# Two constant bf16 matmuls behind each step of a recurrence, in its first half

**Profiler page.** The page is one execution under the profiler, slowest core; times in us unless marked ns, Lnnn a source line. Parts: engine busy times, 40 slices in busy tenths (PEclk is TensorE's granted clock), DMA queues, the critical chain, the costliest instruction groups (busy, mean ns, idle before and its releaser), DMA issues. The chain is left out here.

```text
span 1302.1 us, 12164 instructions
## 1 busy us (share of the span) xinstructions
PE 867.5 (67%) x4498; PEld 536.9 (41%) x4498; DVE 546.3 (42%) x828; ACT 450.8 (35%) x1547; POOL 228.4 (18%) x130
## 2 busy tenths in 40 slices
PE   3807776776757765635555555558899999555985
PEld 1302222222213331323333333337788888334753
DVE  5589999999994553440000000011100001007763
ACT  3435444444432442123333333332222222335542
POOL 2374555555551000020000000000000000001300
PEclk9957888888888557555555555555555555555995
DMA  2020000000000000010000000000000000000000
GB/s 57 5 44 1 0 1 0 1 0 1 0 0 4 1 1 18 8 53 1 1 1 1 1 1 1 1 1 1 1 1 1 1 1 1 1 1 0 1 9 19
DMA packets 9573, 7.72 MB, mean 6 GB/s; under 512 B 7154, under 2 KB 8066, under 8 KB 9224
## 3 DMA queue, kind: packets, MB, share of 16 engines
q1 hardware_dynamic: 9512, 6.93, 2.2%
HBM read 5.09 MB, written 0.26 MB: 4 GB/s over the span
## 5 line engine op out<-in xcount | busy, mean ns | idle before, releaser
L797 PE MATMUL L2p_z<-L2yx,L2v 64*32 64x2 f32 x2048 | 269.5, 199 | 192.6 <-ACT L2yx L807 186.7
L807 ACT ACTIVATE L2yx<-L2p_z 32x2 f32<-32x2 f32 x1024 | 165.2, 161 | 425.9 <-PE L2p_z L797 425.9
L797 PEld LDWEIGHTS L2p_z<-L2yx,L2v 64*32 64x32 f32 x2048 | 181.6, 136 | 276.6 <-ACT L2yx L807 250.3
L566 DVE TENSOR_TENSOR_SCAN hs<-d_a,d_bu 128x1024 f32<-128x1024 f32 x64 | 217.8, 3405 | 0.0
L579 POOL TENSOR_TENSOR hc<-hs,cb 128x1024 f32<-128x1024 f32 x64 | 152.8, 2388 | 142.8 <-DVE hs L566 140.5
L527 PE MATMUL p_y<-hc,ident 128*128 128x512 f32 x256 | 150.8, 721 | 15.0 <-DVE y_seq L551 9.2
L698 DVE COPY xn<-L2yx 32x512 f32<-32x512 f32 x2 | 0.8, 418 | 332.4 <-ACT L2yx L807 264.1
L540 ACT ACTIVATE d_a<-step,decay 128x1016 f32<-128x1016 f32 x64 | 73.1, 1142 | 154.0 <-DVE hs L566 153.4
L1366 PE MATMUL atp_q<-kk,q 128*128 128x32 f32 x384 | 122.0, 412 | 0.0
L1504 POOL COPY xo<-xn 64x256 f32<-64x256 f32 (+1 forms) x6 | 4.0, 693 | 592.5 <-DVE xn L157 592.5
L1366 PEld LDWEIGHTS atp_q<-kk,q 128*128 128x128 f32 x384 | 96.0, 310 | 3.1
(11 more groups left out here) (387 smaller groups left out, 923.6 us busy)
## 6 DMA issues: line engine op xcount, KB each, us to landing
y_seq<-in_pick SPq DMA_DIRECT2D x1, 768.0 KB
b_parts<-part SPq DMA_DIRECT2D x3, 256.0 KB, 3.6
c_parts<-part SPq DMA_DIRECT2D x3, 256.0 KB, 4.4
pos<-in_pos SPq DMA_DIRECT2D x1, 512.0 KB, 3.7
ao<-in_at_o SPq DMA_DIRECT2D x1, 512.0 KB, 3.9
L1w<-in_L_w SPq DMA_DIRECT2D x1, 297.0 KB
L3w<-in_L_w SPq DMA_DIRECT2D x1, 297.0 KB
x_tok<-in_x SPq DMA_DIRECT2D x2, 128.0 KB, 2.9
```

The costliest lines, as they stand in the source:

```text
L566: dve.tensor_tensor_scan(hs[:, v % RING], d_a[:, v % 2], d_bu[:, v % RING], 0.0, ALU.mult, ALU.add).then_inc(sig["scanned"], 1)
L797: pe.matmul(p_z[0:C, t % 2, 0:NB], v[:, 0:C], yx[:, NB * t:NB * (t + 1)], start=True, stop=True).then_inc(s("preact"), 1)
L807: act.activation(yx[0:C, NB * (t + 1):NB * (t + 2)], p_z[0:C, t % 2, 0:NB], ACT.Sigmoid).then_inc(s("state"), 1)
```

**Timings so far.**

| what | value |
|---|---|
| time before, median of 3 runs | 1303.97 us (1303.22 to 1304.68) |
| span of the profiled execution | 1302.1 us |
| TensorE matmul busy | 867.5 us, 67% |
| TensorE weight load busy | 536.9 us, 41% |
| VectorE busy | 546.3 us, 42% |
| ScalarE busy | 450.8 us, 35% |
| first and last matmul of the 1024 steps | 579.1 and 1174.0 us |

**Computes.**

```python
def _L2_ffn_ref(x, W, V, gamma, beta):
    Wx = jnp.einsum('bti,hi->bth', x, W)
    ...                                   # Wx is normalised over batch and time
    Vt = V.T
    def step(yt, wx_t):
        yt = jax.nn.sigmoid(wx_t + yt @ Vt)
        return (yt, yt)
    y0 = jnp.zeros((B, H), dtype=Wx.dtype)
    _, ys = jax.lax.scan(step, y0, jnp.swapaxes(Wx, 0, 1))   # 1024 steps, B = 2, H = 32
    return jnp.swapaxes(ys, 0, 1)
```

**Patch.** A constant bf16 tile `filler` of 128 x 640 elements is set to 0.5 by GpSimd in the block before the steps. Behind each of the steps 0 to 516 TensorE issues two matmuls of 128 x 128 constant weights by 384 constant columns, whose result nobody reads. They write bank 1 of `p_z`; the steps themselves, which alternated between banks 0 and 1, now alternate between the two halves of bank 0. Steps from 517 on are followed by the next layer's matmuls as before.

```diff
+            if not swept:
+                filler = sb(tag + "filler", [128, 128 + BANK], BF16, stack=st)
...
                         pool.memset(yx[0:C, 0:NB * T], 0.0)
+                        if not swept:
+                            pool.memset(filler[:], 0.5).then_inc(s("filler"), 1)
...
                     HALF, ROOTS = T // 2, T // 2 + 24
+                    FILL = 384
+                    p_step = p_z[0:C, 0].rearrange("p (h n) -> p h n", h=2)
...
                             others = first.pe(pe)
+                            pe.wait_ge(s("filler"), 1)
                             for t in range(T):
                                 if t:
                                     pe.wait_ge(s("state"), t)
-                                pe.matmul(p_z[0:C, t % 2, 0:NB], v[:, 0:C], yx[:, NB * t:NB * (t + 1)], start=True, stop=True).then_inc(s("preact"), 1)
-                                if t > HALF + 4:
+                                pe.matmul(p_step[:, t % 2, 0:NB], v[:, 0:C], yx[:, NB * t:NB * (t + 1)], start=True, stop=True).then_inc(s("preact"), 1)
+                                if t <= HALF + 4:
+                                    for _ in range(2):
+                                        pe.matmul(p_z[:, 1, 0:FILL], filler[:, 0:128], filler[:, 128:128 + FILL], start=True, stop=True)
+                                else:
                                     next(others, None)
...
-                                act.activation(yx[0:C, NB * (t + 1):NB * (t + 2)], p_z[0:C, t % 2, 0:NB], ACT.Sigmoid).then_inc(s("state"), 1)
+                                act.activation(yx[0:C, NB * (t + 1):NB * (t + 2)], p_step[:, t % 2, 0:NB], ACT.Sigmoid).then_inc(s("state"), 1)
```

**Predicted.** A serial TensorE-sigmoid chain, 0.51 us a step, was taken to bound the layer's first half; at the raised clock about 0.46, so 0.05 x 517 = 26 us less, with warm-up costing 1 to 3 us: 1279 us, range 1259 to 1301.

**Effect.** The kernel now needs 17.1% more time.

The kernel became slower: 1528.06 us (1526.88 to 1530.12) against 1304.33, a ratio of 1.1715, 95% interval 1.1699 to 1.1732. That is 223.7 us more.

The account below looks back on a forecast made before the run.

Parts of the forecast that it names:

- The step that failed: In the last recurrent layer's first half, two added matmuls per step lift TensorE's clock to 1.0 within a few microseconds.
- the strongest way to the other side: Clock stays at 0.5: fillers take 0.69 us, a step 0.95, kernel about 1531 us; slower overall had chance 0.17.
- The second step that failed: At the raised clock, the longer of TensorE's occupancy and the chain sets each of 517 steps: about 0.46 us.
- The columns: Price of a filler's 384 columns at granted clock 1.00: about 0.17 us, two fillers 0.35 us.
- The step's own passes: TensorE's two small f32 passes per step: an estimated 0.10 to 0.13 us at the doubled clock, in place of 0.26.
- The milder rival: Filler with exposed weight reload makes a step 0.53 us even at full clock, about 1314 us; slower overall had 0.17.
- The chain's gain: The serial TensorE-sigmoid chain by itself shrinks by an estimated 0.05 to 0.10 us a step, to 0.41 to 0.46.
- The second half: Steps after the fillers stop: their short matmuls lose the raised clock again, so no gain was counted there.

**Why the prediction was wrong.**

- **The step that failed: the fillers (the two constant matmuls behind each step) would lift the clock to 1.0 within a few microseconds.** They did not. TensorE stood at the 1.2 GHz level (granted clock 0.50) through all 517 steps, although the profile shows it 100% busy, and each step waited for the fillers ahead of it in TensorE's queue: 0.20 us of its own passes plus 0.75 us of fillers, 0.95 us in place of 0.515. Times 517 that is the whole loss of 224 us. The prediction named this case as the strongest way to the other side, with 0.95 us and 1531 us; measured were 0.948 and 1528.06. What it described is what happened, and the prediction had given a slower kernel a chance of 0.17. That the size agreed so closely is in part luck: it added 0.26 us for the step's passes and 0.69 for the fillers, where 0.20 and 0.75 were measured, and the two errors of 0.06 cancel. The 0.26 is the time for which the profile shows the passes as busy; the fillers' own start comes 0.20 us after the step's.
- **What showed that the clock was the larger part.** With 24 dense matmuls ahead of the first step and the same fillers, the clock was 1.00 through all 517 steps and the kernel took 1346.97 us: 181 us less than the change, the burst's own 7 us included. With normally distributed numbers in the filler it stayed at 0.50 and 1526.99 us, so the constant data was not it. With four fillers a step the clock did rise, during the fourth step, and the kernel took 1508.06 us, less than with two.
- **The argument behind the failed step.** The prediction saw 100% busy stretches at 0.50 and concluded that long moving operands would do what short ones did not. It took the clock of a stretch with dense 512-column matmuls for that of a stream in which fillers alternate with the step's own short passes. In these runs two fillers a step held a clock that was up but did not raise one that was down, and one filler a step did not even hold it. What precisely the chip weighs was not isolated and stays open.
- **The second step that failed: at the raised clock a step would take 0.46 us.** It took 0.58, so the change would have lost some 34 us (0.065 x 517) even at 1.00. The columns were sized right (0.17 us a filler; measured 0.163). Missing was a further 0.10 us once per step. In the trace it lies between the last filler and the next step's weight load, 0.26 us in place of the 0.163 from one filler to the next; it is as long as a weight load (97 ns for the filler's, 106 ns for the step's), but whether it is one was not isolated. The step's own passes took 0.15 us, not 0.10 to 0.13. The milder rival, a step of 0.53 us from an exposed reload of the filler's weights, expected such a term but also put it too small.
- **The chain's gain was put a little too large.** The prediction had 0.41 to 0.46 us for the chain at the raised clock; it took 0.47, both in the first ten steps of a kernel with the burst and one filler of 384 columns a step, and in steps without any filler, right after the fillers of the burst kernel had ended and before its clock fell. Doubling the clock took only 0.04 us off TensorE's part, 0.30 to 0.26, as the sigmoid's 0.16 us and the hand-over did not change. All there was to gain is 0.045 x 517 = 23 us.
- **What was right.** The second half got nothing: in the kernel with the burst the clock was back at 0.50 once the fillers had ended, and the second half took 328.5 us after the change as before. That the cost is occupancy is shown by the opposite case: with one filler of 128 columns, which ends before the state is back, the kernel took 1303.18 us beside 1304.54.

A warning stood in the trace of the kernel before. The prediction rested on one stretch in which 512-column matmuls ran at 1.00; a few microseconds later the same kind of work, 100% busy too, ran at 0.50 (first TensorE's matmuls from 205.20 us on, then two windows with PE's busy time first and PEclk third from the end):

```profile
205.20 2.86 PE L527 MATMUL p_y<-hc,ident 128*128 128x512 f32 x4
...
206.00:207.00 1.00, 1.00 (x3) 0.34 (x1) 1.00 (x1) 0.00 (x0) 0.00 (x0) 0.50 0.00 0
207.00:208.00 1.00, 1.00 (x3) 0.30 (x2) 1.00 (x2) 0.77 (x1) 0.73 (x1) 0.50 0.00 0
```

So already there, long moving operands and a full busy share did not by themselves say at which level a stretch would run.

The Trainium skill ("TensorE: Matmul & The Clock Gate", What's actually happening) states that the array is throttled by default, that activity releases it, and that the gate knows only half and full rate. The traces agree on the two rates, 0.50 and 1.00, with other values only in windows in which it changed. The same section has a sustained busy stretch lead to 2.4 GHz. The burst of dense matmuls did so; but 490 us of steps and fillers that the profile shows as 100% busy stayed at 0.50, and the measurement decides: a PE column at 100% is by itself no evidence that the clock will rise.

**What to carry to other kernels.**

Work that is put into an engine's idle gap must fit the gap at the clock that is there before it, not at the one it is meant to bring: two fillers that took 0.75 us, in a gap of 0.32, cost 0.43 us a step. Here they would not have fitted at the raised clock either: 0.43 us in a gap of 0.32 (0.47 less 0.15). Before paying for a higher clock, size what it can give to the chain (here 0.045 of 0.515 us), and look at PEclk, not at the busy share, to see whether it was granted. Raising a clock and holding it are two questions, and a burst ahead of the loop tells them apart.

**What the runs showed of the hardware that was not expected.**

- The same stream of steps and fillers ran for 490 us at a granted clock of 0.50, and after a burst of 24 dense 512-column matmuls for 300 us at 1.00. The clock depended on what had come before.
- With one filler a step, the clock that the burst had raised was lost within ten steps, between 591 and 593 us, with PE shown 100% busy before and after.
- More useless work was faster: four fillers a step 1508.06 us, two 1528.06, as the clock rose with four and not with two.
- A small f32 step gains little from the doubled clock: TensorE's 0.30 us up to the sigmoid became 0.26.
